# Third pass of a graph kernel: gathered rows as TensorE's weights, scaled one-hots moving

### Which function is being tuned?

```python
row_f = concatenate([row, loop]); col_f = concatenate([col, loop])
deg  = segment_sum(ew_f, col_f)
dinv = where(deg > 0, rsqrt(deg), 0)
norm = dinv[row_f] * ew_f * dinv[col_f]
msg  = (x @ conv_w)[row_f] * norm[:, None]
out  = segment_sum(msg, col_f) + conv_b
```

### What does the change do?

In the third pass each unit's rows become the stationary operand and its scaled one-hot moves, so the product comes out as 128 features x 40 nodes, in the layout of the accumulator. All eight units accumulate in one place in PSUM over the whole array. The copy of the sums by ScalarE, the turning product, its stacked identity and their semaphores are gone; VectorE adds straight from the sums. PE's wait for a free PSUM buffer is now on the additions. The order of the additions stays, the fourth one at the end of the loop body.

```diff
 def weighted_sums(c, s):
     pe.wait_ge(p2.onehot, c * SLOTS + (s + 1))
-    pe.wait_ge(s_copied, c * SLOTS + (s + 3))
+    pe.wait_ge(p2.added, c * SLOTS + (s + 3))
     for u in range(UNITS):
-        o = u % TILES * TILE
-        last = nc.tensor.matmul(psum[o:o + WIN, s % 2, 0:C], onehot[:, s, u, :], rows2[:, s, u, :],
-                                start=(u < TILES), stop=(u >= UNITS - TILES), tile_position=(0, o))
+        last = nc.tensor.matmul(psum[:, 6 + s % 2, 0:WIN], rows2[:, s, u, :], onehot[:, s, u, :],
+                                start=(u == 0), stop=(u == UNITS - 1))
     last.then_inc(p2.used, 1)
-def turn_sums(c, s):
-    pe.wait_ge(s_copied, c * SLOTS + (s + 1 + SLOTS))
-    pe.wait_ge(p2.added, c * SLOTS + (s + 3))
-    pe.sem_inc(s_gate)
-    nc.tensor.matmul(psum[:, 6 + s % 2, 0:WIN], sums_sb[:, s % 2, :], stacked[0:TALL, :],
-                     start=True, stop=True).then_inc(s_turned, 1)
 ...
     for s in range(SLOTS):
         weighted_sums(c, s)
         look_up(c, s)
-        turn_sums(c, s)
 ...
     # ScalarE
     copy_meta(b * (SLOTS * UNITS) + (s + AHEAD) * UNITS, s + AHEAD)
-    act.wait_ge(p2.used, c * SLOTS + (s + 1 + SLOTS))
-    act.wait_ge(s_turned, c * SLOTS + (s + 1))
-    nc.scalar.activation(sums_sb[:, s % 2, :], psum[0:TALL, s % 2, 0:C], ACT.Copy).then_inc(s_copied, 1)
     scale(c * SLOTS + (s + 2), (s + 1) % SLOTS)
 ...
 def add_sums(c, w, s):
-    dve.wait_ge(s_turned, c * SLOTS + (s + 3))
+    dve.wait_ge(p2.used, c * SLOTS + (s + 1 + SLOTS))
     dve.wait_ge(p2.added, c * SLOTS + (s + SLOTS))
 ...
+def step(c, b, s):
+    low_one_hot(c, s)
+    w = weigh(c, b, s + 1)
+    if s:
+        add_sums(c, w, s - 1)
```

More of the change, by code:

```diff
@@ L230, in graph_kernel @@
         picked = scratch[:, o3:o3 + KEPT * NT].rearrange("p (u t) -> p u t", u=KEPT)
[L231 to L236, removed]
+        assert o3 + KEPT * NT <= 5 * BLK
         taken0 = [0]
@@ L403, in graph_kernel @@
         s_meta = sem("p2_kept_meta_ready")
-        s_copied = sem("p2_sums_copied")
         s_wt = sem("p2_weights_ready")
-        s_stack = sem("p2_stacked_identity")
-        s_turned = sem("p2_sums_turned")
         s_gathered = sems("p2_rows_gathered", SLOTS)
@@ L1096, in _ @@
             act.wait_ge(s_parts, 1)
-            act.sem_inc(s_copied, SLOTS)
             def copy_meta(at, m):
@@ L1570, in _ @@
             dve.wait_ge(s_s2c, NBLK)
-            nc.vector.tensor_tensor(stacked, ident[:, 0:WIN], ident[:, TILE:TILE + WIN], ALU.add).then_inc(s_stack, 1)
             dve.sem_inc(p2.added, SLOTS)
@@ L1615, in _ @@
                 with dve.Fori(0, NB) as b:
-                    c = c0 + b
                     for s in range(SLOTS):
[L1618 to L1622, removed]
+                        step(c0 + b, b, s)
+                    add_sums(c0 + b, load_offset(b, SLOTS - 1), SLOTS - 1)
                 next_round()
```

### What did one profiled run look like?

One profiled execution on the slowest core, in us unless ns is written; L12 is line 12 of the kernel. 1 busy time (PEld: TensorE's weight loads), 2 busy tenths in 40 slices (PEclk: granted clock), 3 DMA queues, 4 the chain that ended last, 5 costly groups with the idle time before them and its releaser, 6 DMA issues.

```text
span 8415.8 us, 220341 instructions
## 1 busy us (share of the span) xinstructions
PE 6049.0 (72%) x66486; PEld 5226.7 (62%) x66486; DVE 4514.3 (54%) x20344; ACT 3255.6 (39%) x9247; POOL 5895.8 (70%) x6108
## 2 busy tenths in 40 slices
PE   4999998888997666666666666666666656666665
PEld 4888887777886555555555555555555545556655
DVE  7777777777777333333333333333333357776677
ACT  3444444444445222222222222222222236665565
POOL 6777777777775777777777777777777755555554
PEclk7999999999998555555555555555555579898898
DMA  3222222222225444444444444444444466666665
GB/s 115 60 61 60 60 61 60 60 60 60 60 60 141 117 120 119 119 119 120 119 119 119 119 119 119 119 120 120 120 120 120 120 162 197 195 198 191 190 199 151
DMA packets 942732, 982.31 MB, mean 117 GB/s; under 512 B 295532, under 2 KB 789478, under 8 KB 942442
## 3 DMA queue, kind: packets, MB, share of 16 engines
q0 software_dynamic: 248592, 517.70, 23.6%
q1 hardware_dynamic: 353577, 294.08, 12.2%
q10 hardware_dynamic: 340530, 170.14, 7.4%
HBM read 782.42 MB, written 202.27 MB: 117 GB/s over the span
## 4 chain that ended last, share of the span: by engine, by line
POOL 48%; issue 25%; PE 11%; DVE 7%; ACT 6%; DMA 1%; DVEq 1%; POOLq 0%; ACTq 0%; SPq 0%
POOL arena L627 35%; POOL arena L639 12%; ACT arena L1107 5%; PE psum L935 4%; DVE arena L1592 2%; PE psum L805 2%; PE psum L755 2%; PE psum L923 1%; DMA arena<-in_x_dram,idx 1%; PE psum L741 1%; DVE arena L1249 1%; DVE arena L1323 1%; DVEq L1335 0%; ACT y_all L1040 0%; DVE acc L1155 0%
## 5 line engine op out<-in xcount | busy, mean ns | idle before, releaser
L627 POOL DMA_INDIRECT arena<-table,idx x4040 | 3849.1, 953 | 1717.4 <-issue 1127.9
L639 POOL DMA_INDIRECT arena<-in_x_dram,idx x1944 | 1888.3, 971 | 625.9 <-issue 604.4
L1005 ACT ACTIVATE arena<-psum 128x294 bf16<-128x294 f32 x2608 | 1086.9, 417 | 1323.4 <-PE psum L741 1190.5
L869 PE MATMUL psum<-ident,arena 128*40 128x128 f32 x3248 | 760.4, 415 | 1081.4 <-DVE arena L1249 1081.4
L1514 DVE TENSOR_TENSOR arena<-psum,arena 128x512 f32<-128x512 f32 x404 | 279.5, 692 | 2163.8 <-DMA arena<-table,idx 2151.8
L877 PE MATMUL psum<-arena 40*128 40x64 f32 x6464 | 1402.9, 408 | 0.2
L805 PE MATMUL psum<-arena,y_all 128*128 128x96 bf16 x15876 | 1390.8, 210 | 0.0
L877 PEld LDWEIGHTS psum<-arena 40*128 40x128 f32 x6464 | 1347.8, 317 | 43.9 <-ACT arena L1073 11.7
L805 PE MATMUL psum<-arena 128*128 128x96 bf16 x7938 | 1266.4, 211 | 0.0
L869 PEld LDWEIGHTS psum<-ident,arena 128*40 128x40 f32 x3248 | 437.5, 145 | 1281.5 <-issue 1129.7
L805 PEld LDWEIGHTS psum<-arena,y_all 128*128 128x128 bf16 x15876 | 1161.1, 101 | 38.0
(11 more groups left out here) (226 smaller groups left out, 8051.1 us busy)
## 6 DMA issues: line engine op xcount, KB each, us to landing
edge_rows<-arena ACTq DMA_DIRECT2D x404, 384.0 KB, 3.3
arena<-edge_rows SPq DMA_DIRECT2D x404, 384.0 KB
arena<-src_lo SPq DMA_DIRECT2D x406, 192.0 KB
arena<-table,idx POOLq DMA_INDIRECT x4040
arena<-in_x_dram,idx POOLq DMA_INDIRECT x1944
arena<-x_pad SPq DMA_DIRECT2D x162, 64.0 KB
x_part<-arena ACTq DMA_DIRECT2D x162, 64.0 KB
table<-arena SPq DMA_DIRECT2D x14, 672.0 KB, 4.9
```

The lines of the kernel that those rows point to most:

```text
L627: pool.indirect_dma_start(out=place[:, s, u, :], out_offset=None, in_=table, in_offset=bass.IndirectOffsetOnAxis(idx[:, s, u:u + 1], 0)).t ...
L639: pool.indirect_dma_start(out=rows0[:, k % SLOTS0, u, :], out_offset=None, in_=x, in_offset=bass.IndirectOffsetOnAxis(idx0[:, q:q + 1], 0) ...
L869: last = nc.tensor.transpose(oh_psum(at % 2)[:, u * P:(u + 1) * P], onehot[:, at, u, :], ident[:, :])
L1005: nc.scalar.activation(cnt[:, half * HALF:(half + 1) * HALF, j * SPAN:(j + 1) * SPAN], psum[:, j % RING, 0:HALF * SPAN].rearrange("p (h d) ...
```

### What were the times without the change?

| | before |
|---|---|
| timed, median of 2 | 8437.46 us |
| profiled execution | 8417.6 us |
| its span | 8415.8 us |
| PE busy | 6049.0 us (72%) |
| PEld busy | 5226.7 us (62%) |
| DVE busy | 4514.3 us (54%) |
| ACT busy | 3255.6 us (39%) |
| POOL busy | 5895.8 us (70%) |

### What was expected?

The ring through ScalarE was taken to bound the third pass; cutting it leaves a second ring, 3.45 us a group. Over 404 groups that gives back at most 101 us, about half lost to half-clock stretches: 8,390 us, range 8,300 to 8,580.

### Did it help?

The kernel now needs 5.5% more time.

| | before | after |
|---|---|---|
| timed, median of 2 | 8437.46 us | 8898.9 us (8898.22 to 8899.57) |
| profiled execution's span | 8415.8 us | 8897.7 us |
| PE busy | 6049.0 us (72%) | 7011.0 us (79%) |
| PEld busy | 5226.7 us (62%) | 6332.4 us (71%) |
| ACT busy | 3255.6 us (39%) | 3178.8 us (36%) |

The ratio is 1.0547, 95% interval 1.0502 to 1.0592: 5.5% slower, by 461 us. The first two passes are as before, within some 10 us; nearly all of the loss lies in the third pass, whose additions (L1580 after the change) run from 6867.6 to 8825.7 us, where they ran from 6857.4 to 8345.1 us: 470 of the 482 us between the two profiled spans.

What follows compares the result with a forecast made beforehand.

Steps and rivals of the forecast that it cites:

- The ring through ScalarE: Third pass, before: scalings, PE's eight sums, copy of the sums, next scalings; claimed to bound at 3.38 us a group undisturbed.
- a second ring: Third pass: weight, scalings, sums, look-up and selection for m+2, weight; claimed 6.81 us for two groups, 3.40 for one.
- Eight sums: PE's sums of one third-pass group in the new form; estimated at least 1.95 us, against 1.07 us before.
- a group 3.45 us: Third-pass group after the change at full clock, with some 0.05 us for the fourth group's add waiting for its sums.
- half-clock stretches at a mean of 0.89: Third-pass clock as before the change; claimed to hurt the longer sums more and take about half of the 101 us.
- the 101 us that may be won: Most that the third pass gives back at full clock: 0.25 us a group over 404 groups.
- the likeliest case: Whole kernel: time stays within 2% of the kernel before; chance 0.67.
- The strongest way to the other side: Third pass: sums of 3.5 us and look-ups of 1.7 bind PE; about 8,550 us at 40%; chance of slower 0.20.

### Why was the prediction wrong?

The main cause of the measured 5.5%: with the sums moving 40 columns a product, the granted clock of TensorE stays at 0.50 (1.2 GHz) through the whole third pass, and at that clock sums and look-up fill TensorE for 4.88 us a group, where a group took 3.70 us before. It is shown by one run in which only the moved columns change: with each one-hot moved three times over, 120 columns a product, the clock is 1.00 and the kernel takes 8325.52 us instead of 8898.9.

Point by point, for a forecast of 8,390 us (8,300 to 8,580) and most likely within 2%:

- *The ring through ScalarE (scalings, sums, copy of the sums, next scalings) bounds the pass and the change cuts it; a second ring, from a group's weight over scalings, sums and look-up to the weight of the group after next, takes 6.81 us for two groups, so that little is won.* Right in the main, as far as the clock is full: in the kernel with the one-hots moved three times two groups take 6.95 to 7.26 us, and TensorE waits for ScalarE, which waits for the weight. After the change as it stands TensorE never waits in the pass, and no ring binds. With the change undone and the old kernel brought to the full clock by needless products, the time is 8334.9 us, against 8328.63 us for the new form at the full clock.
- *Eight sums cost about 1.95 us instead of 1.07 at the full clock, and a group 3.45 us.* Right in size: 1.87 us in the kernel with seven needless products of 294 columns a group, whose clock is 1.00, and 3.44 us a group; with the one-hots moved three times 2.01 and 3.49 us.
- *The clock stays about as it was, with half-clock stretches at a mean of 0.89, which take about half of the 101 us that may be won.* This step failed: the clock was put at its old mean without a reason, and it was 0.50 from the pass's beginning to its end. Nothing in the forecast asked what had held the clock at 0.89: TensorE's busy share rose, and the likeliest case took for granted that the clock would do no worse. Yet the share of busy time doesn't tell the two apart. TensorE was busy 1,200 of 1,200 us at a clock of 0.50 after the change, and 1,199.79 of 1,200 us at a clock of 1.00 with seven needless products of 294 columns a group.
- *The strongest way to the other side: fewer moving columns let the clock fall, and PE binds above 5 us a group; with 40% of the pass so, 8,550 us.* The mechanism is the one that came true, at the full length of the pass and not 40% of it, and at 4.88 us: the durations of sums and look-up, 3.60 and 1.67 us, overlap where one follows the other. It had been weighed too light, and its time stopped short: 404 groups at 1.174 us more (1,200 / 246 less 1,200 / 324) are 474 us, near the 461 us measured. The sum was off too: with 5 us for 40% of the groups and 3.45 us for the rest the forecast's own terms give 8,437 - 101 + 0.4 x 404 x 1.55, about 8,590 us and not 8,550, already past the top of its range. The trace of before held a hint: in the second pass, in which TensorE waits for VectorE for up to 18.6 us at a time, the granted clock was 0.51 (2900 to 6700 us), so the half level was there to be met for thousands of microseconds, and the one other place with products of this form, in the first pass at a clock of 0.97 (900 to 2600 us), had them among bf16 products of 96 and 294 columns.

Three rivals are out. That the new form is too dear at any clock: with more work on TensorE, the 294-column products, the kernel takes 8318.01 us. That products or weight loads count and not columns: the same seven products with one column left the clock at 0.50, and the time rose to 9003.16 us. That the pass only keeps the clock that it is entered with: a burst of 100 products of 294 columns ahead of the loop lifted the clock to 1.00, it was back at 0.50 within 12 us of the burst's end, and the time was 8888.62 us.

The Trainium skill says on its page "TensorE: Matmul & The Clock Gate" (section "What's actually happening") that the half rate is the default state and that activity releases it. The two levels agree with these runs, 0.50 and 1.00. Records that read busy all the time don't tell which of them holds, as the two 1,200 us stretches above show. The same page (section "LDWEIGHTS (loading the stationary operand)") has the load's time go by the number of weight columns, columns divided by 1.2, in ns; worked out from it, an estimate of 107 ns for 128. The trace agrees for float32 weights at the full clock: 16 loads in 1.86 us, each about 0.19 us long, are (1.86 - 0.19) / 15 = 0.11 us a pass. Elsewhere it does not, and the measurement decides: at the half clock 16 such loads took 3.53 us, 0.21 us a pass, and 18 bf16 loads of 128 columns took 0.93 us at the full clock, 0.05 us a pass.

What stays open is how many columns are enough, as nothing between 40 and 120 a product was tried, and by what the added columns bring the clock: no run separates their number from the time that they take beside the loads.

### What carries over to other kernels?

When operands of a product change places, count what moves as well as what is loaded: here 16 passes of 128 columns became 16 of 40, and the clock fell from 0.89 to 0.50 with them. Read the granted clock of the stretch beside PE's busy share, since a busy PE may be a slow one, and price the change at both clock levels before giving a chance to either. Where the clock is low and TensorE is not the bound at full clock, moving more columns that nobody needs is a cheap test: it took 573 us off here.

### What did the runs show of the hardware?

- More work made the kernel faster: seven products of 294 columns a group, with output nobody uses, took it from 8898.9 to 8318.01 us.
- The kernel before had lost time to the clock as well: five such products a group, in TensorE's idle time, brought its third pass from a mean of 0.89 to 1.00 and the kernel from 8421.95 to 8334.9 us, 1.0% (0.9 to 1.2%).
- Columns behind 128-column float32 weights were nearly free at the full clock: the 16 loads of a group took 1.88 us and its products 1.87 us with 40 columns a product (in the run with the 294-column products), and 1.86 and 2.01 us with 120.
- A bf16 product of one column cost 0.03 us at half clock: seven of them added 0.23 us to a group, with the same 128 columns of weights each time.
